# A transformer of four attention and expert layers: batch 0's sum and norm moved ahead of the second head group's keys, and the last expert layers' first rows ahead of the second run's weights

## The chip, the cores and the metric

The kernel runs on one core of a Trainium2 chip. The metric is the device time of one execution, in microseconds (us); the number given for a kernel is the median of its runs.

## The reference, cut to what matters

Eight sublayers in a row, each added to its input: four times an attention over a context and then a layer of experts.

```python
x = x + _L0_xattn_ref(_layernorm(x), ctx_1024, ...)          # x [4, 512, 128], ctx [4, 154, 128]
x = x + _L0_ffn_ref(_layernorm(x), ...)
x = x + _L1_xattn_ref(ctx_1024, ctx_1024, _layernorm(x), mask, ...)   # 16 heads of 8: "second attention"
x = x + _L1_ffn_ref(_layernorm(x), ...)
x = x + _L2_xattn_ref(_layernorm(x), ctx_1024, ...)
x = x + _L2_ffn_ref(_layernorm(x), ...)                       # "third expert layer", top 2 of 8
x = x + _L3_xattn_ref(_layernorm(x), ctx_1024, ctx_1024, ...)
x = x + _L3_ffn_ref(_layernorm(x), ...)                       # "last expert layer", top 2 of 8
```

The second attention and the experts of the last two layers, in short:

```python
k, v, q = keys @ Wk.T, values @ Wv.T, queries @ Wq.T          # per head, 8 wide
attn = softmax(where(mask == 0, -1e20, q @ k.T) / sqrt(128))
x += (attn @ v) @ Wo.T + bo
top_vals, top_idx = top_k(x @ wg, 2); w = softmax(top_vals)   # per token
x += sum over e of w[e] * (act(x @ W1[e]) @ W2[e])            # biases in the last layer
```

## The kernel before

**Streams.** Each engine has a hand-written stream of instructions, and semaphores tie them together. SyncE (SP) issues DMAs, TensorE (PE) multiplies and transposes, ScalarE (ACT) copies and takes exponentials, VectorE (DVE) does maxima, sums and splits, GpSimd (POOL) does adds, powers and scattered DMAs. An engine that waits holds all that stands behind it in its stream. PSUM banks go round in an order given by a list of names (`ring1`).

**Second attention** (`heads1`). There are 4 batches b of 512 tokens (4 tiles of 128) and 4 groups g of 4 heads, so 16 stages `st = 4 g + b`; a stage makes 8 score tiles (`scores(st, m)`, L3109), their maxima on DVE (`maxima`, L2124) and exponentials on ACT (`exps`, L1411). Ahead of a stage stands `queries` (PE L3095, ACT L1401 `q_hi`, DVE L2116 `q_pk`). The keys and values of a group are made by `prep1(g, i)`: i = 0 and 1 are the two halves of the keys (PE L3076, ACT L1394 `kz_hi`, four DVE splits `kz` L2101 each), i = 2 and 3 the values (`vv` L2106, `vr` L2108). Groups 0 and 1 are made up front, groups 2 and 3 in stages 4 to 11, one `prep1` a stage.

The attention's input is the sum that the first expert layer leaves: per batch two results lie in memory and come back by DMA as `acc` and `y_second`. For batch 0, DVE adds them to `x_tok` (L2082, L2085) after ACT has weighted `y_second` (`second_share`, L1441); for batches 1 to 3 POOL does that sum (`add_second`, L1054, L1057) and DVE adds it (L1751). Then DVE takes the norm's statistics (L1699, L1702, L1707 `ln_v`); all of that for one batch is `normal_first(b)`. POOL takes the power (`rstd`, L885), DVE scales (`scale(2, b)`: L1713 `ln_r`, L1716 `xn_tok`), PE transposes (`xT_of`, L2704) and ACT copies (L1165). `idle_products` (L2714) are products of an identity with itself, whose result nobody reads. POOL also adds the output bias to `x_tok` (L1092, four adds) and writes zeros to `blankq`, with which SP fills buffers in memory.

**The last two expert layers** (`region(l)`, l = 2 and 3). Tokens sorted by expert lie in memory and are worked off in 23 runs. Per run k SP asks for the expert's weights (`weights(k)`, two DMAs, L714 and L715) and for the tokens' rows (`rows(k)`, L723); PE turns the rows (`columns(k)`, L2819; ACT copies them, L1212), multiplies with the first weights (`hidden(k)`, L2831) and with the second (`down(k)`, L2844). From run 4 on `weights(k)` waits until `down(k - 4)` is through. In the last layer 14 idle products stand ahead of `columns(0)`.

Of the kernel before, what the change touches and what calls it, by code (L numbers as in the profile page):

```python
# [6 lines left out]
def xattn_moe_stack(nc, t, out):  # L7
# [10 lines left out]
    B, S, D = t["x"].shape  # L18
    SK = t["ctx_1024"].shape[1]
    P = 128  # L20
# [85 lines left out]
    def ring1():  # L106

        names = [("w", 0)] + [("prep", g, i) for g in range(2) for i in range(4)] + [("q", 0)]
        for st in range(NST):
            late, later = 0 < st, 2 <= st  # L110
            names += [("pt", st - 1, 1)] * late + [("prep", st // B + 1, st % B)] * (B <= st < NST - B) + BEHIND1.get((st, "A"), [])
            names += [("pt", st - 1, 2), ("pt", st - 1, 3)] * late + [("o", st - 2)] * later + BEHIND1.get((st, "C"), [])
            names += [("q", st + 1)] * (st + 1 < NST) + [("pt", st - 1, 4)] * late + BEHIND1.get((st, "D"), []) + [("pt", st, 0)]
# [38 lines left out]
    with ExitStack() as ctx:  # L152
# [494 lines left out]
        def _(sp):  # L647
# [56 lines left out]
            def region(l):  # L704
# [145 lines left out]
        def _(pool):  # L850
# [208 lines left out]
            def normalise_heads(l):  # L1059
# [22 lines left out]
                if l == 1:  # L1082
# [7 lines left out]
                    for b in range(B):  # L1090
                        pool.wait_ge(ln_ok, B * 2 + b + 1)
                        pool.tensor_tensor(x_tok[:, tiles(b), :], x_tok[:, tiles(b), :], bo1[:, :].rearrange("p (a d) -> p a d", a=1).broadcast_to([P, TB, D]), ALU.add).then_inc(p_add, 1)  # L1092
                    pool.memset(blankq[:, :, 0:D + 1], 0.0)
                    pool.memset(blankq[:, :, D + 1:D + 2], float(2 * (SPARE + NRUN * RUN))).then_inc(q_blank, 1)
                    for st in range(NST):
# [5 lines left out]
                        pool.tensor_copy(pr1[st % 2][:, :, :, 0:SK - P], pe1[st % 2][:, :, :, P:SK]).then_inc(n_pr, 1)  # L1101
                    return
# [43 lines left out]
        def _(act):  # L1146
# [238 lines left out]
            def heads1():  # L1385
# [69 lines left out]
                exps(0, 1)  # L1455
                xT_of(s, 1)
                exps(0, 2)
# [3 lines left out]
                exps(0, 5)  # L1461
                xT_of(s, 2)
                exps(0, 6)
                exps(0, 7)
                copy_pt(0, 0)
                xT_of(s, 3)
                for st in range(1, NST):
# [3 lines left out]
                    if B <= st < NST - B:  # L1471
# [199 lines left out]
        def _(dve):  # L1671
# [399 lines left out]
            def heads1():  # L2071
# [87 lines left out]
                scale(2, 2, x_tok, True)  # L2159
                normal_first(3)  # L2160
                maxima(0, 2)
                maxima(0, 3)
                maxima(0, 4)
                queries(1)
                maxima(0, 5)
                scale(2, 3, x_tok, True)
                maxima(0, 6)
                maxima(0, 7)
                for st in range(1, NST):
                    maxima(st, 0)  # L2170
                    copy_pt(st - 1, 1)
                    maxima(st, 1)
                    maxima(st, 2)
                    if B <= st < NST - B:
# [503 lines left out]
        def _(pe):  # L2678
# [122 lines left out]
            def region(l):  # L2801
# [261 lines left out]
            def heads1():  # L3063
# [129 lines left out]
                scores(0, 1)  # L3193
                xT_of(s, 1)
                scores(0, 2)
# [3 lines left out]
                scores(0, 5)  # L3199
                xT_of(s, 2)  # L3200
                scores(0, 6)
                transposes(0, 0)
                xT_of(s, 3)
                scores(0, 7)
                for st in range(1, NST):
# [4 lines left out]
                    if B <= st < NST - B:  # L3210
# [399 lines left out]
```

## Time and profile before

| | us |
|---|---|
| median of 3 runs (1235.87 to 1241.44) | 1239.07 |
| the profiled execution's own time | 1240.28 |
| its span | 1238.2 |
| PE busy | 1048.1 (85%) |
| DVE busy | 720.4 (58%) |
| ACT busy | 644.9 (52%) |
| POOL busy | 570.5 (46%) |

The span runs from the first to the last instruction of one execution. Busy time counts computing instructions alone. The profile also follows a chain of work back from the last instruction, at each step to what released it; a time saved on that chain is a time saved, until another chain comes last. The granted clock of PE is given as a share of 2.4 GHz: 0.50 is the lower of its levels, 1.2 GHz.

### The profile page before, as it was taken

The numbers are of one execution on the slowest core, as the hardware profiler recorded it, in microseconds if no ns is written. First come the engines' busy times: TensorE is split into PE (matmuls) and PEld (weight loads), VectorE is DVE, ScalarE is ACT, GpSimd is POOL, SyncE is SP. The second block draws the span as 40 slices with busy tenths as digits, with TensorE's granted clock in tenths as the row PEclk, the third lists the DMA queues.
The fourth block names the chain that finished last, engine by engine and source line by source line (L and its number), as shares of the span: only waits on it lengthen the run. The fifth ranks groups of instructions, "written<-read, shape, count | busy, mean of one in ns | idle before, by whom it ended". The sixth has DMA issues, their size and how long they took to land.

```text
span 1238.2 us, 22097 instructions
## 1 busy us (share of the span) xinstructions
PE 1048.1 (85%) x6764; PEld 801.8 (65%) x6764; DVE 720.4 (58%) x2452; ACT 644.9 (52%) x2117; POOL 570.5 (46%) x920
## 2 busy tenths in 40 slices
PE   4988999759889989779999995676799999954995
PEld 3875889735556667656767664566466777633995
DVE  5575354486676771376767784312876767751444
ACT  2344323338778724258878763222387888730331
POOL 5223665341000152557555656365385555564452
PEclk9986999959999989889999996698899999975997
DMA  3003556588700124100000001363300000013666
GB/s 62 12 26 98 170 171 202 158 150 341 271 1 2 35 67 137 61 19 19 1 19 15 5 4 44 89 182 117 86 19 1 2 1 2 1 37 109 196 205 184
DMA packets 116003, 102.84 MB, mean 83 GB/s; under 512 B 18027, under 2 KB 97571, under 8 KB 115888
## 3 DMA queue, kind: packets, MB, share of 16 engines
q1 hardware_dynamic: 105280, 82.71, 22.9%
q0 software_dynamic: 8448, 17.20, 4.2%
q10 hardware_dynamic: 2160, 1.53, 0.5%
q8 instruction: 56, 0.92, 0.3%
q14 instruction: 59, 0.48, 0.1%
HBM read 65.04 MB, written 36.36 MB: 82 GB/s over the span
## 4 chain that ended last, share of the span: by engine, by line
PE 61%; DVE 15%; issue 6%; ACT 5%; another core or an unknown queue 4%; POOL 4%; DMA 3%; SPq 2%; DVEq 0%; ACTq 0%; POOLq 0%
PE ps L2934 4%; PE ps L2831 4%; PE ps L2739 4%; PE ps L2844 4%; PE ps L2741 4%; PE ps L2740 4%; PE ps L2948 4%; PE ps L3467 3%; PE ps L3471 3%; PE ps L3123 2%; PE ps L2962 2%; PE ps L3480 2%; ACT ex L1294 2%; PE ps L2714 2%
## 5 line engine op out<-in xcount | busy, mean ns | idle before, releaser
L1294 ACT ACTIVATE ex<-ps,nmx 128x154 f32<-128x154 f32 x512 | 194.4, 392 | 70.0 <-DVE nmx L2243 68.5
L1078 POOL TENSOR_TENSOR pp<-ex,rc 128x256 f32<-128x256 f32 x256 | 158.0, 617 | 144.3 <-DVE rc L2248 143.5
L2243 DVE TENSOR_REDUCE nmx<-ps 128x2 f32<-128x308 f32 x256 | 119.5, 469 | 62.2 <-PE ps L2741 61.5
L915 POOL DMA_INDIRECT yq_d<-yq,ids_q x78 | 74.9, 960 | 90.7 <-DVE yq L2001 71.9
L2934 PEld LDWEIGHTS ps<-ident,pp 128*128 128x128 f32 x640 | 74.2, 142 | 56.5 <-POOL pp L1079 49.3
L2739 PE MATMUL ps<-kp,q_s 128*128 128x308 f32 x256 | 95.8, 374 | 13.0 <-ACT ex L1294 10.1
L1294 ACT ACTIVATION_READ_ACCUMULATOR ex<-ps,nmx 128x1 f32 x512 | 105.2, 205 | 0.0
L2934 PE MATMUL ps<-ident,pp 128*128 128x128 f32 x640 | 100.7, 281 | 3.8 <-POOL pp L1079 3.8
L1411 ACT ACTIVATE pe<-ps,nmx 128x154 f32<-128x154 f32 x256 | 84.6, 396 | 27.9 <-DVE nmx L2124 27.0
L885 POOL TENSOR_TENSOR ln_r<-ln_v,mhalf 128x4 f32<-128x4 f32 x32 | 34.7, 1084 | 110.9 <-DVE ln_v L1707 87.5
L2831 PE MATMUL ps<-xc_q,w_q 128*128 128x256 f32 (+1 forms) x276 | 64.5, 375 | 18.6 <-issue 13.3
L2740 PE MATMUL ps<-kp,q_s 128*128 128x308 f32 x256 | 79.3, 310 | 0.0
L2741 PE MATMUL ps<-kp,q_s 128*128 128x308 f32 x256 | 79.2, 309 | 0.0
L2571 DVE SCALAR_TENSOR_TENSOR h_r<-ps,bias_r,g_r 128x256 f32<-128x256 f32 (+1 forms) x92 | 34.6, 437 | 75.0 <-ACT g_r L1569 56.3
L896 POOL DMA_INDIRECT xq_d<-xe,slot_q x64 | 61.9, 968 | 29.2 <-issue 17.5
L2124 DVE TENSOR_REDUCE nmx<-ps 128x2 f32<-128x308 f32 x128 | 58.4, 474 | 26.6 <-PE ps L3110 26.2
L1079 POOL TENSOR_TENSOR pp<-ex,rc 128x52 f32<-128x52 f32 x256 | 71.4, 279 | 0.0
L2948 PE MATMUL ps<-pt_s,vv 128*64 128x512 f32 x256 | 69.0, 618 | 1.4 <-ACT pt_s L1307 1.4
L2001 DVE TENSOR_SCALAR yq<-ps,xq 128x128 f32<-128x128 f32 x78 | 24.3, 346 | 78.1 <-PE ps L2844 42.9
L1212 ACT ACTIVATE xc_q<-ps 128x256 f32<-128x256 f32 (+1 forms) x46 | 16.1, 352 | 101.4 <-PE ps L2819 76.3
L1101 POOL COPY pr<-pe 128x416 f32<-128x416 f32 x16 | 8.6, 538 | 126.8 <-ACT pe L1411 126.8
L2831 PEld LDWEIGHTS ps<-xc_q,w_q 128*128 128x128 f32 x276 | 47.9, 204 | 26.3 <-issue 15.8
(477 smaller groups left out, 2844.2 us busy)
## 6 DMA issues: line engine op xcount, KB each, us to landing
w_r<-in_L_ffn_W SPq DMA_DIRECT2D x69, 256.0 KB
xq_d<-blankq SPq DMA_DIRECT2D x4, 4160.0 KB, 23.9
w_q<-in_L_ffn_W SPq DMA_DIRECT2D x46, 256.0 KB
w_q<-in_L_ffn_w SPq DMA_DIRECT2D x46, 128.0 KB
xq<-xq_d SPq DMA_DIRECT2D x24, 130.0 KB
w_s<-in_L_ffn_W SPq DMA_DIRECT2D x8, 256.0 KB
w_e<-in_L_ffn_W SPq DMA_DIRECT2D x8, 256.0 KB, 5.0
acc<-yq_d SPq DMA_DIRECT2D x8, 256.0 KB, 4.5
```

Of the source, the lines that this page charges most:

```text
L915: pool.indirect_dma_start(yq_d[:, :], bass.IndirectOffsetOnAxis(ap=ids_q[:, c:c + 1], axis=0), yq[k % NY][:, h, :], None).then_inc(q_out[k ...
L1078: pool.tensor_tensor(pp[st % 2][:, m % 4, 2 * j:2 * j + 2, :], w[:, :, 0:P], r.broadcast_to([P, 2, P]), ALU.mult)
L1079: pool.tensor_tensor(pp[st % 2][:, m % 4, 4, :].rearrange("p (h c) -> p h c", h=4)[:, 2 * j:2 * j + 2, 0:SK - P], w[:, :, P:SK], r.broadca ...
L1294: ins = act.activation(ex[:, tt % NEX, j, :], ps[:, tt % 3, j * SK:(j + 1) * SK], ACT.Exp, bias=nmx8[:, tt % 8, j:j + 1], accum_out=sm8[:, ...
L1411: ins = act.activation(pe1[st % 2][:, m % 4, m // 4 * 2 + j, 0:SK], ps[:, tt % 3, j * SK:(j + 1) * SK], ACT.Exp, bias=nmx8[:, tt % 8, j:j ...
L2243: dve.tensor_reduce(nmx8[:, tt % 8, :], ps[:, tt % 3, 0:2 * SK].rearrange("p (h s) -> p h s", h=2), AX.X, ALU.max, negate=True).then_inc(n ...
L2739: mm(bank, w[0], x[0], start=first, stop=False)
L2740: mm(bank, w[0], x[1], start=False, stop=False)
L2741: return mm(bank, w[1], x[0], start=False, stop=last)
L2831: last = mm(ps[:, k % 2 * 2 + c // 2, c % 2 * RUN:c % 2 * RUN + P * TALL[k]], w1_q[k % NQ][:, c * P:(c + 1) * P], xc_q[k % 2][:, 0:P * TAL ...
L2934: last = pe.transpose(ps[:, bank, k * P:(k + 1) * P], pp[st % 2][:, k, c, :], ident[:, :])
L2948: last = mm(ps[64 * i:64 * i + 64, 5 + j, :], vv[g % 2][:, b, 64 * h:64 * h + 64], pt_s[h][:, :], start=True, stop=False)
```

## The change

In the second attention, only the first half of group 1's keys (`prep1(1, 0)`) is still made up front; the other three parts are made in stages 1 to 3, as those of the later groups are in theirs. On DVE batch 0's sum and statistics stand ahead of that first half, and its scaling right behind it; the sums, statistics and scalings of the other batches go down between the maxima of stage 0, the last scaling into stage 1. PE's turning of batches 1 to 3 goes with them, and PE has 12, 3 and 4 idle products around batch 0's turning and queries. POOL's four bias adds go to stages 1 to 4, and the zeros of `blankq` behind stage 0's copy. In the last two expert layers, SP asks for the rows of runs 0 and 1 ahead of the weights of run 1, and PE does `hidden(0)` ahead of `columns(1)`; the last layer has 8 idle products in place of 14.

```diff
@@ ring1
-names = [("w", 0)] + [("prep", g, i) for g in range(2) for i in range(4)] + [("q", 0)]
+names = [("w", 0)] + [("prep", 0, i) for i in range(4)] + [("prep", 1, 0), ("q", 0)]
@@ SP, region(l)
                 weights(0)
-                weights(1)
                 sp.wait_ge(q_xs, 16 * 2 * TB * (B - 1) * (l - 1))
                 rows(0)
                 rows(1)
+                weights(1)
                 weights(2)
@@ POOL, second attention
-                    for b in range(B):
-                        pool.wait_ge(ln_ok, B * 2 + b + 1)
-                        pool.tensor_tensor(x_tok[:, tiles(b), :], x_tok[:, tiles(b), :], bo1...)
-                    pool.memset(blankq[:, :, 0:D + 1], 0.0)
-                    pool.memset(blankq[:, :, D + 1:D + 2], ...).then_inc(q_blank, 1)
                     for st in range(NST):
...
                         pool.tensor_copy(pr1[st % 2]..., pe1[st % 2]...).then_inc(n_pr, 1)
+                        if 1 <= st <= B:
+                            b = st - 1
+                            pool.wait_ge(ln_ok, B * 2 + b + 1)
+                            pool.tensor_tensor(x_tok[:, tiles(b), :], x_tok[:, tiles(b), :], bo1...)
+                        if st == 0:
+                            pool.memset(blankq...)
@@ ACT, heads1
-                for g in range(2):
-                    prep1(g, 0)
-                    prep1(g, 1)
-                for b in range(B):
-                    second_share(b)
+                prep1(0, 0)
+                prep1(0, 1)
+                second_share(0)
+                second_share(1)
+                prep1(1, 0)
+                second_share(2)
+                second_share(3)
@@ DVE, heads1
-                for i in range(4):
-                    prep1(1, i)
                 normal_first(0)
+                prep1(1, 0)
+                scale(2, 0, x_tok, True)
                 normal_first(1)
-                scale(2, 0, x_tok, True)
-                normal_first(2)
-                scale(2, 1, x_tok, True)
                 queries(0)
                 maxima(0, 0)
                 maxima(0, 1)
-                scale(2, 2, x_tok, True)
-                normal_first(3)
+                scale(2, 1, x_tok, True)
                 maxima(0, 2)
                 maxima(0, 3)
+                normal_first(2)
                 maxima(0, 4)
                 queries(1)
                 maxima(0, 5)
-                scale(2, 3, x_tok, True)
+                scale(2, 2, x_tok, True)
                 maxima(0, 6)
+                normal_first(3)
                 maxima(0, 7)
                 for st in range(1, NST):
                     maxima(st, 0)
                     copy_pt(st - 1, 1)
                     maxima(st, 1)
+                    if st == 1:
+                        scale(2, 3, x_tok, True)
                     maxima(st, 2)
-                    if B <= st < NST - B:
+                    if st < NST - B:
                         prep1(st // B + 1, st % B)
@@ PE, region(l)
-                idle_products(2, 0 if l == 2 else 14)
+                idle_products(2, 0 if l == 2 else 8)
                 columns(0)
+                hidden(0)
                 columns(1)
-                hidden(0)
@@ PE, heads1
-                for i in range(4):
-                    prep1(1, i)
+                prep1(1, 0)
+                pe.wait_ge(s_y, NRUN)
+                idle_products(0, 12)
                 xT_of(s, 0)
+                idle_products(0, 3)
                 queries(0)
+                idle_products(0, 4)
                 scores(0, 0)
```

DVE at the start of the second attention. Before (`kz` are keys of group 1, first one half and then the other; `x_tok` L2082 begins batch 0's sum, L1751 those of batches 1 and 2, `xn_tok` is a batch scaled):

```order
L2108 COPY vr_107<-ps 128x4x8
L2101 SCALAR_TENSOR_TENSOR kz_98<-kz_hi_99,neg_lo,ps 32x308 x4
L2101 SCALAR_TENSOR_TENSOR kz_98<-kz_hi_100,neg_lo,ps 32x308 x4
L2106 COPY vv_106<-ps 128x16x8
L2108 COPY vr_108<-ps 128x4x8
L2082 SCALAR_TENSOR_TENSOR x_tok<-acc,r_w,x_tok 128x128 x4
L2085 TENSOR_TENSOR x_tok<-x_tok,y_second 128x512
L1699 BN_STATS ln_st<-x_tok 128x6 x4
L1702 BN_AGGR ln_mv<-ln_st 128x2 x4
L1707 TENSOR_SCALAR ln_v<-ln_mv 128x4
L1751 TENSOR_TENSOR x_tok<-x_tok,acc 128x512
```

And after, up to batch 0's scaling and the start of batch 1's sum:

```order
L2113 COPY vr_107<-ps 128x4x8
L2087 SCALAR_TENSOR_TENSOR x_tok<-acc,r_w,x_tok 128x128 x4
L2090 TENSOR_TENSOR x_tok<-x_tok,y_second 128x512
L1704 BN_STATS ln_st<-x_tok 128x6 x4
L1707 BN_AGGR ln_mv<-ln_st 128x2 x4
L1712 TENSOR_SCALAR ln_v<-ln_mv 128x4
L2106 SCALAR_TENSOR_TENSOR kz_98<-kz_hi_99,neg_lo,ps 32x308 x4
L1718 TENSOR_TENSOR ln_r<-ln_r,row_any 128x4
L1721 TENSOR_SCALAR xn_tok<-x_tok,ln_mv,ln_r 128x128 x4
L1756 TENSOR_TENSOR x_tok<-x_tok,acc 128x512
```

Between the first key split and batch 0's scaling stand four splits now, where eight splits, two copies and two batches' statistics stood. What went down from there shows in stage 1, on DVE after (`nmx` are maxima, `pt_s` the copies of stage 0's turned probabilities):

```order
L2138 COPY pt_s_69<-ps 128x512
L2129 TENSOR_REDUCE nmx<-ps 128x2
L1718 TENSOR_TENSOR ln_r<-ln_r,row_any 128x4
L1721 TENSOR_SCALAR xn_tok<-x_tok,ln_mv,ln_r 128x128 x4
L2129 TENSOR_REDUCE nmx<-ps 128x2
L2106 SCALAR_TENSOR_TENSOR kz_98<-kz_hi_100,neg_lo,ps 32x308 x4
L2129 TENSOR_REDUCE nmx<-ps 128x2
```

Batch 3's scaling and the second half of the keys stand between stage 1's maxima. On SP, at the start of the last expert layer, before (`w_q` are weights, `xq` rows; the loads and ISA rows fetch the expert's and the row's number):

```order
L715 DMA w_q_202<-in_L_ffn_W 128x4x128
L711 TENSOR_LOAD expert_q
L714 ISA
L714 DMA w_q_199<-in_L_ffn_W 128x512
L715 DMA w_q_203<-in_L_ffn_W 128x4x128
L720 TENSOR_LOAD row_q
L723 ISA
L723 DMA xq_206<-xq_d 128x260
```

And after:

```order
L715 DMA w_q_202<-in_L_ffn_W 128x4x128
L720 TENSOR_LOAD row_q
L723 ISA
L723 DMA xq_206<-xq_d 128x260
L720 TENSOR_LOAD row_q
L723 ISA
L723 DMA xq_207<-xq_d 128x260
L711 TENSOR_LOAD expert_q
```

The first rows follow the first run's weights directly, and the second run's weights stand behind the second rows. On PE, there, before (`xq` rows turned, then multiplied with `w_q`):

```order
L2714 MATMUL ps<-ident_bf 128x512 x14
L2819 MATMUL ps<-ident,xq_206 128x128 x2
L2819 MATMUL ps<-ident,xq_207 128x128 x2
L2831 MATMUL ps<-xc_q_220,w_q_198 128x256 x4
L2831 MATMUL ps<-xc_q_221,w_q_199 128x256 x4
```

And after:

```order
L2719 MATMUL ps<-ident_bf 128x512 x8
L2824 MATMUL ps<-ident,xq_206 128x128 x2
L2836 MATMUL ps<-xc_q_220,w_q_198 128x256 x4
L2824 MATMUL ps<-ident,xq_207 128x128 x2
L2836 MATMUL ps<-xc_q_221,w_q_199 128x256 x4
```

The second run's turning moved from ahead of the first run's product to behind it, and six idle products are gone.

## Rows read from the trace of the kernel before

**Rows 1.** The page's chain of work that ended last, by engine.

```profile
PE 61%; DVE 15%; issue 6%; ACT 5%; another core or an unknown queue 4%; POOL 4%; DMA 3%; SPq 2%; DVEq 0%; ACTq 0%; POOLq 0%
```

**Rows 2.** Chain of waits into the second attention: start us, us, what.

```profile
250.46 0.52 DVE kz L2101
...
255.28 1.15 DVE x_tok L2082 x4
...
258.67 0.60 DVE x_tok L1751
...
261.22 0.07 DVE ln_r L1713
...
263.43 1.13 PE ps L2704 x4
...
265.33 2.06 PE ps L3095 x2
...
268.91 0.63 PE ps L3109
```

**Rows 3.** Timeline there: start, us, engine, line, operation, tiles, [idle before <-releaser].

```profile
251.35 2.44 ACT L1441 ACTIVATE y_second<-y_second,r_w 128x128 f32<-128x128 f32 x8
...
258.75 1.42 POOL L885 TENSOR_TENSOR ln_r<-ln_v,mhalf 128x4 f32<-128x4 f32 x1 [3.56 <-DVE ln_v L1707]
...
261.32 2.06 DVE L1716 TENSOR_SCALAR xn_tok<-x_tok,ln_mv,ln_r 128x128 f32<-128x128 f32 x4
...
266.47 1.11 DVE L1716 TENSOR_SCALAR xn_tok<-x_tok,ln_mv,ln_r 128x128 f32<-128x128 f32 x4
...
272.48 1.02 PE L3095 MATMUL ps<-xnT,wP 128*128 128x512 f32 x2
...
278.12 1.02 DVE L1713 TENSOR_TENSOR ln_r<-ln_r,row_any 128x4 f32<-128x4 f32 x1
```

**Rows 4.** Stretches: us, busy PE, PEld, DVE, ACT, POOL, PE's clock, DMA share, GB/s.

```profile
268.91:287.44 18.53, 13.85 (x68) 9.12 (x68) 13.37 (x38) 11.39 (x34) 7.44 (x8) 0.82 0.32 116
295.76:304.56 8.80, 8.61 (x66) 5.09 (x58) 5.89 (x14) 7.58 (x21) 0.54 (x1) 1.00 1.02 407
316.55:327.93 11.38, 9.54 (x68) 5.36 (x60) 8.07 (x18) 8.04 (x23) 0.54 (x1) 0.99 1.02 372
336.62:345.83 9.21, 9.21 (x98) 5.92 (x90) 6.09 (x15) 7.73 (x21) 0.54 (x1) 1.00 0.00 0
...
272.00:273.00 1.00, 1.00 (x6) 0.50 (x4) 0.93 (x3) 0.09 (x1) 0.00 (x0) 0.84 0.00 0
```

**Rows 5.** The same for DVE alone: us, DVE busy, clock, DMA share, GB/s.

```profile
268.11:287.44 19.33, 14.12 (x39) 0.80 0.36 119
```

**Rows 6.** Chain of waits at the start of the third expert layer.

```profile
796.67 0.39 ACT xc_q L1212
...
797.19 3.75 PE ps L2831 x8
800.95 0.43 PE ps L2819 x2
```

**Rows 7.** Chain of waits at the start of the last expert layer.

```profile
1137.48 5.73 PE ps L2714 x14
...
1143.99 3.69 PE ps L2831 x16
1147.69 0.22 PE ps L2819 x2
```

**Rows 8.** Timeline there: the DMA queue of SP, and a use of the first rows.

```profile
1137.33 0.33 SPq L714 DMA_DIRECT2D w_q<-in_L_ffn_W  x1
...
1138.63 1.14 SPq L723 DMA_DIRECT2D xq<-xq_d  x2
...
1142.32 0.16 DVE L1993 SCALAR_TENSOR_TENSOR ids_q<-spare_r,xq 128x2 int32<-128x2 f32 x1 [6.84 <-DMA xq<-xq_d]
```

**Rows 9.** Stretches there, columns as in rows 4.

```profile
1142.00:1143.00 1.00, 1.00 (x4) 0.45 (x3) 0.16 (x1) 0.00 (x0) 0.00 (x0) 0.64 0.93 274
1155.00:1203.00 48.00, 48.00 (x342) 44.94 (x341) 22.27 (x78) 14.49 (x40) 24.56 (x27) 1.00 0.70 209
```

More of the change, by code:

```diff
@@ L106, in ring1 @@
     def ring1():
-        names = [("w", 0)] + [("prep", g, i) for g in range(2) for i in range(4)] + [("q", 0)]
+        names = [("w", 0)] + [("prep", 0, i) for i in range(4)] + [("prep", 1, 0), ("q", 0)]
         for st in range(NST):
             late, later = 0 < st, 2 <= st
-            names += [("pt", st - 1, 1)] * late + [("prep", st // B + 1, st % B)] * (B <= st < NST - B) + BEHIND1.get((st, "A"), [])
+            names += [("pt", st - 1, 1)] * late + [("prep", st // B + 1, st % B)] * (1 <= st < NST - B) + BEHIND1.get((st, "A"), [])
             names += [("pt", st - 1, 2), ("pt", st - 1, 3)] * late + [("o", st - 2)] * later + BEHIND1.get((st, "C"), [])
@@ L1089, in normalise_heads @@
                     rstd(2, 3)
-                    for b in range(B):
-                        pool.wait_ge(ln_ok, B * 2 + b + 1)
-                        pool.tensor_tensor(x_tok[:, tiles(b), :], x_tok[:, tiles(b), :], bo1[:, :].rearrange("p (a d) -> p a d", a=1).broadcast_to([P, TB, D]), ALU.add).then_inc(p_add, 1)
-                    pool.memset(blankq[:, :, 0:D + 1], 0.0)
-                    pool.memset(blankq[:, :, D + 1:D + 2], float(2 * (SPARE + NRUN * RUN))).then_inc(q_blank, 1)
                     for st in range(NST):
@@ L1101, in normalise_heads @@
                         pool.tensor_copy(pr1[st % 2][:, :, :, 0:SK - P], pe1[st % 2][:, :, :, P:SK]).then_inc(n_pr, 1)
+                        if 1 <= st <= B:
+                            b = st - 1
+                            pool.wait_ge(ln_ok, B * 2 + b + 1)
+                            pool.tensor_tensor(x_tok[:, tiles(b), :], x_tok[:, tiles(b), :], bo1[:, :].rearrange("p (a d) -> p a d", a=1).broadcast_to([P, TB, D]), ALU.add).then_inc(p_add, 1)
+                        if st == 0:
+                            pool.memset(blankq[:, :, 0:D + 1], 0.0)
+                            pool.memset(blankq[:, :, D + 1:D + 2], float(2 * (SPARE + NRUN * RUN))).then_inc(q_blank, 1)
                     return
@@ L1455, in heads1 @@
                 exps(0, 1)
+                exps(0, 2)
                 xT_of(s, 1)
-                exps(0, 2)
                 exps(0, 3)
@@ L1461, in heads1 @@
                 exps(0, 5)
+                exps(0, 6)
                 xT_of(s, 2)
-                exps(0, 6)
                 exps(0, 7)
                 copy_pt(0, 0)
-                xT_of(s, 3)
                 for st in range(1, NST):
@@ L1470, in heads1 @@
                     exps(st, 1)
-                    if B <= st < NST - B:
+                    if st == 1:
+                        xT_of(s, 3)
+                    if st < NST - B:
                         prep1(st // B + 1, st % B)
@@ L2172, in heads1 @@
                     maxima(st, 1)
+                    if st == 1:
+                        scale(2, 3, x_tok, True)
                     maxima(st, 2)
-                    if B <= st < NST - B:
+                    if st < NST - B:
                         prep1(st // B + 1, st % B)
@@ L3187, in heads1 @@
                 prep1(0, 3)
-                for i in range(4):
-                    prep1(1, i)
+                prep1(1, 0)
+                pe.wait_ge(s_y, NRUN)
+                idle_products(0, 12)
                 xT_of(s, 0)
+                idle_products(0, 3)
                 queries(0)
+                idle_products(0, 4)
                 scores(0, 0)
                 scores(0, 1)
+                scores(0, 2)
                 xT_of(s, 1)
-                scores(0, 2)
                 scores(0, 3)
@@ L3199, in heads1 @@
                 scores(0, 5)
+                scores(0, 6)
                 xT_of(s, 2)
-                scores(0, 6)
                 transposes(0, 0)
-                xT_of(s, 3)
                 scores(0, 7)
@@ L3209, in heads1 @@
                     scores(st, 1)
-                    if B <= st < NST - B:
+                    if st == 1:
+                        xT_of(s, 3)
+                    if st < NST - B:
                         prep1(st // B + 1, st % B)
```

## The prediction

> **What bounds the kernel now.** I read the chain that ended last, then the chain of waits and the timeline at the three places that the change touches, then stretches of the span. PE makes up 61% of the chain, DVE 15% [rows 1], so an edit pays where PE waits, and costs where it puts something between PE's products. There are three such places.
>
> *Second attention, start.* The chain runs through DVE: it splits all of group 1's keys from 250.46, begins batch 0's sum at 255.28, then batch 1's at 258.67, and only at 261.22 goes on to batch 0's scaling; PE turns batch 0 at 263.43, makes queries at 265.33 and the first scores at 268.91 [rows 2]. PE is at 1.2 GHz meanwhile; one microsecond of 272 to 273 shows the clock on its way up, 0.84 [rows 4]. The following stretch, up to DVE's part of the queries of stage 2 at 287.44 (which stands late in stage 1, so the stretch is nearly two stages), takes 18.53 us with PE busy 13.85 and DVE 13.37 [rows 4]; a plain stage takes 8.80, with PE busy 8.61 [rows 4].
>
> *Third expert layer, start.* PE's chain is ACT's copy (796.67), the eight products of runs 0 and 1 in one piece (797.19, 3.75 us), the next turning [rows 6].
>
> *Last expert layer, start.* 14 idle products fill 1137.48 to 1143.21, the products of runs 0 and 1 stand at 1143.99 to 1147.68 [rows 7]; from 1155 to 1203 PE has no gap (48.00 of 48.00) [rows 9], so what is won or lost before is passed on whole.
>
> **A, second attention: what leaves the front.** Batch 0's sum no longer waits for the eight splits and the value copies (250.46 to 255.28, 4.82 us), nor its scaling for batch 1's sum (258.67 to 261.22, 2.55) [rows 2]. What is late next: ACT weights `y_second` of the first two batches from 251.35 on, 2.44 for both [rows 3], so batch 0's part has landed by then; I put the landing at 250.3, an estimate with 251.35 as its bound. Batch 0's sum and statistics took 3.39 (255.28 to 258.67) [rows 2]; ending with what POOL's adds hold, `ln_v` is there by 254.4. POOL has batch 1's add first, then takes the power, 1.42 [rows 3]; meanwhile DVE does four splits, about 2.2 (half of the 4.36 that eight take of the 4.82). Scaling starts at 256.6 and takes 1.3 to 2.1 [rows 3]: `xn_tok` is ready between 257.9 and 259.0, I take 258.4, against 263.43 before: 5.0 earlier. The added idle products: 12 ahead of the turning cost 12 x 0.41 = 4.9 (5.73/14 = 0.41 each [rows 7]) and end at about 254.3, under that wait. Three ahead of the queries (1.23) cover ACT's copy and its hand-over (265.33 - 263.43 - 1.13 = 0.77 [rows 2]), 0.5 too long; four ahead of the scores (1.64) cover `q_hi` and `q_pk` (268.91 - 265.33 - 2.06 = 1.52), 0.1 too long. So the first scores come 5.0 - 0.6 = **4.4 earlier**, at 264.5. PE's new wait for `s_y` is for a copy long done, and costs nothing.
>
> **A, what comes back.** DVE's work between the first scores and the queries of stage 2 grows by batch 1's scaling (1.3, at 2.06 to 1.11 by what POOL does [rows 3]), batch 2's statistics (2.2, a little under the 2.55 of batch 1) and the second half of the keys (2.2): 5.7. Saved is the hold of `ln_r` at 278.12, 1.02 where 0.15 is usual, beside POOL's three bias adds [rows 3]: 0.9. Does it fit into waits? DVE is busy 14.12 of 19.33 there [rows 5], so 5.2 are waits, but they are of the kind that a DVE stream meets between maxima and PE's next scores, and a stage with one half of keys in it, in the middle of the kernel, is 11.38 against 8.80 [rows 4]: 2.6 longer for 2.2 of DVE work, nothing absorbed. I take no absorption: 5.7 - 0.9 = **4.8 later**. The value parts go into stages 2 and 3; a stage with such a part is 9.21 against 8.80 [rows 4] at most: **0.3 later** for both, PE being full there. The sum of A is 4.4 - 4.8 - 0.3 = **-0.7** (a loss). POOL's bias adds go from a stretch in which POOL sits idle to another; `blankq`'s zeros come behind stage 0's copy, which is about when they came before, since the four adds waited for the last scaling. SP's fills behind them last long past neither.
>
> The moved bias adds could hold DVE elsewhere. The rows show `ln_r` at 1.02 beside them and `xn_tok` at 2.06 beside POOL's sum, at 1.11 without [rows 3]. The Trainium skill ("SBUF — State Buffer", "SBUF: two separate sides") says that DVE's operations with two operands in SBUF and GpSimd share one pair of ports, that one of them has it for a whole instruction and the other stops. By that rule batch 3's scaling in stage 1 could be held once by batch 0's bias add, which would give back the 0.9 and make A -1.6; by the rows the maxima, which read PSUM, go on, and I keep -0.7.
>
> Bounds of A: if the 5.7 fit into stage 0's waits but for the keys' stage (2.6), and PE runs at 2.4 GHz from the turning on (queries 1.02 in place of 2.06, and half of 1.13 [rows 2, 3], 1.6 together), A is 4.4 + 1.6 - 2.6 - 0.3 = +3.1. If the clock stays at 1.2 GHz through stage 0, PE's 13.85 busy at 0.82 become 22.7 at 0.50, 4.2 over the 18.53: A is -4.9.
>
> **B, third expert layer.** `hidden(0)` starts as before, at 797.19. The turning of run 1 now comes behind it and ACT copies after that: 0.43 + 0.39 + 0.16 for hand-over [rows 6] stand on PE's path, where PE before had it under ACT's copy for run 0. That is 1.0 lost; the last part of it falls where the clock rises, which halves the work left: **-0.7**. Rows 0 and 1 are long there, so SP's new order wins nothing here. Bounds: -1.0, and 0 if the weights of a later run are what PE waits for next.
>
> **C, last expert layer.** SP asks for rows 0 at 1137.33 in place of 1138.63 [rows 8], 1.3 earlier. The first use of the rows shows at 1142.32 [rows 8], so they land by 1141.0 at the latest. Eight idle products end at 1137.48 + 8 x 0.41 = 1140.8 [rows 7]. Turning takes 0.43 at the lower clock, copy and hand-over 0.55 [rows 6]: `hidden(0)` starts at 1142.0 in place of 1143.99. The clock rose at about 1142.7 (0.64 over 1142 to 1143 [rows 9]). The eight products of a run take 1.85 at 2.4 GHz (half of 3.69 [rows 7]); 0.7 at the lower clock do 19% of them, the rest ends at 1144.2. Then turning and copy of run 1, 0.22 [rows 7] + 0.55, and `hidden(1)` ends at 1146.8 in place of 1147.69: **+0.9**. Weights of run 1, asked for behind the rows, are needed at 1145.0, over 5 us after that: covered. Bounds: the clock rises only after `hidden(0)`: it ends at 1145.7, `hidden(1)` at 1148.3, -0.6; rows land at 1140.8 and the clock is up at 1142: +1.5.
>
> The rows show only this one rise of the clock there, after 14 idle products without a gap. The Trainium skill ("TensorE: Matmul & The Clock Gate", "Part 1: The HAM clock gate") warns that how many products run slowly at a start differs from run to run. By that rule fewer idle products with a gap behind them could leave `hidden(0)` slow, and C would be the -0.6; by the row it is +0.9.
>
> **Sum.** -0.7 - 0.7 + 0.9 = -0.5: the profiled execution, 1240.28 (span 1238.2, and 2.08 around it that nothing touches), would be 1240.8. The median before stands 1.21 under that execution, so the forecast is **1239.6**: no change that can be told, 0.5% of this kernel (about what a measurement can tell) being 6.2 us. Its own range is A from -2 to +1, B and C half-way to their bounds: 1237.5 to 1242.0.
>
> **Rivals.** *Faster: the waits of stage 0 take the moved work.* For it: 5.2 us of DVE waits [rows 5], and idle products that may have the clock up by the first scores. Against it: the stage with keys, which absorbed nothing [rows 4]. A +3.1, B 0, C +1.5: 4.6 less, 1234.5. *Slower: the clock stays low.* PE now waits between spaced pieces of stage 0 (turning, idle products, queries) and at the starts of both expert layers; if the granted clock stays at 0.50 until stage 1, DVE's work is no longer what counts, and A -4.9, B -1.0, C -0.6 give 6.5 more, 1245.6. It decides from the point where the clock comes up after the old 272 to 279, counted from the first scores some 4 us later than before. Against it: 12 idle products in a row come shortly ahead. *The rows weren't last.* In the last layer the 14 idle products end after the rows are used at 1142.32; if the first rows land late in spite of the new order, `columns(0)` waits for them where idle products stood, C is 0 and the time 1240.5.
>
> **How the numbers follow.** Forecast 0.55, faster rival 0.20, rows not last 0.12, slower rival 0.13. Faster by over 0.5% (under 1232.9) lies beyond the faster rival's price and needs more than it: 0.08. Slower by over 0.5% (over 1245.3) is about half of the slower rival's chance: 0.06. Within: 0.86. The range leaves out part of both rivals: 1234.0 to 1243.5.
>
> **What would show each step.** Right: DVE's first `xn_tok` piece near 256.6, first scores near 264.5, the queries of stage 2 some 0.4 later than 287.44; a gap of about 1 us between the products of runs 0 and 1 in both expert layers; `hidden(0)` of the last layer near 1142 (shifted by what A and B gave). Wrong: the queries of stage 2 several us early (stage 0 absorbed the work), a clock of 0.50 in stage 0's second half, or `hidden(0)` of the last layer not earlier against the end of its route.

## The result, and the profile after

| | before | after |
|---|---|---|
| median, us | 1237.4 (31 runs, 1232.92 to 1246.88) | 1243.14 (31 runs, 1236.76 to 1251.25) |
| ratio to before | | 1.0046 (95% interval 1.0031 to 1.0061) |
| span of the profiled execution, us | 1238.2 | 1241.8 |

The changed kernel is slower by 0.46%, some 5.7 us (3.8 to 7.5 by the interval), a little under the 0.5% that were called no change. The runs of either kernel lie 14 us apart, so one trace against another says little of 6 us: each place that the change touches has to be looked at by itself, in several traces.

The page of the changed kernel, busy time and the chain by engine, answers [rows 1]: nothing in the sums moves.

```profile
PE 1051.2 (85%) x6777; PEld 800.5 (64%) x6777; DVE 719.2 (58%) x2452; ACT 644.6 (52%) x2117; POOL 567.6 (46%) x920
...
PE 61%; DVE 15%; issue 6%; ACT 5%; POOL 4%; another core or an unknown queue 3%; DMA 3%; SPq 2%; DVEq 0%; ACTq 0%; POOLq 0%
```

**Second attention.** The chain of waits of the changed kernel (start, us, what) answers [rows 2]. This execution comes to the place 3.57 us ahead of that of before, by code that is the same; so 3.57 belongs on top when its times are held against before's.

```profile
254.34 0.85 DVE xn_tok L1721 x3
...
255.24 1.12 PE ps L2709 x4
256.36 1.28 PE ps L2719 x3
257.64 1.71 PE ps L3100 x2
259.34 1.70 PE ps L2719 x4
261.04 0.21 PE ps L3114
```

The keys are gone from it; batch 0 is turned at 255.24, 258.81 in before's count, in place of 263.43. Now DVE's timeline in the changed kernel (start, us, engine, line, operation, tiles, what it waited for), the longer waits:

```profile
260.01 0.75 DVE L2121 SCALAR_TENSOR_TENSOR q_pk<-q_hi,neg_lo,ps 128x512 fp32r<-128x512 f32 x1 [2.57 <-ACT q_hi L1403]
...
268.76 0.75 DVE L2121 SCALAR_TENSOR_TENSOR q_pk<-q_hi,neg_lo,ps 128x512 fp32r<-128x512 f32 x1 [1.22 <-ACT q_hi L1403]
...
279.43 0.48 DVE L2129 TENSOR_REDUCE nmx<-ps 128x2 f32<-128x308 f32 x1 [2.22 <-PE ps L3115]
284.70 0.75 DVE L2121 SCALAR_TENSOR_TENSOR q_pk<-q_hi,neg_lo,ps 128x512 fp32r<-128x512 f32 x1 [0.73 <-ACT q_hi L1403]
```

From the first queries to those of stage 2, DVE alone (us, busy, clock, DMA share, GB/s), which answers [rows 5]:

```profile
260.01:284.70 24.69, 18.60 (x57) 0.84 0.57 165
```

DVE has 18.60 us of work there in place of 14.12, and waits 6.1 in place of 5.2. The largest wait is new: 2.22 for a score tile of stage 1, at 279.43. In PE's stream that tile stands behind batch 3's turning, which waits for DVE's scaling, and behind the products of the keys.

**Third expert layer.** Chain of the changed kernel, against [rows 6]:

```profile
795.98 0.39 ACT xc_q L1214
796.37 0.14 issue
796.51 2.05 PE ps L2836 x4
798.55 0.44 PE ps L2824 x2
799.02 0.39 ACT xc_q L1214
799.41 0.14 issue
799.55 2.04 PE ps L2836 x4
```

The four products of run 0 start 0.68 earlier than before, as all around them in this execution; those of run 1 follow after 1.0 for turning, copy and hand-over. And all eight run at 1.2 GHz, as does what follows up to 803.6. Stretches of the changed kernel and then of the kernel before (us, busy PE, PEld, DVE, ACT, POOL, PE's clock, DMA share, GB/s):

```profile
802.00:803.00 1.00, 1.00 (x7) 1.00 (x6) 0.00 (x0) 0.87 (x2) 0.00 (x0) 0.50 0.00 0
803.00:804.00 1.00, 1.00 (x6) 0.95 (x5) 0.24 (x1) 0.00 (x0) 0.00 (x0) 0.69 0.00 0
```

```profile
801.00:802.00 1.00, 1.00 (x9) 1.00 (x8) 0.00 (x0) 0.59 (x2) 0.00 (x0) 0.81 0.00 0
802.00:803.00 1.00, 1.00 (x7) 0.89 (x7) 0.63 (x3) 0.28 (x1) 0.00 (x0) 1.00 0.00 0
```

The clock rises in the microsecond from 803 and not in that from 801. Counted from the end of what stands ahead of the region (794.73, and 795.42 before), that is 8.9 us after it in place of 6.0: 2.1 us are lost up to the fifth run's products in this pair of traces.

**Last expert layer.** Chain of the changed kernel, against [rows 7], where the idle products start 2.10 later (1139.58 against 1137.48):

```profile
1139.58 3.52 PE ps L2719 x8
1143.11 0.44 PE ps L2824 x2
...
1143.57 0.39 ACT xc_q L1214
1143.96 0.14 issue
1144.10 3.75 PE ps L2836 x8
1147.85 0.44 PE ps L2824 x2
...
1148.32 0.39 ACT xc_q L1214
1148.71 0.14 issue
1148.85 1.97 PE ps L2836 x8
```

The first run's products come 4.52 after the start of the idle products, where they came 6.51 after it: 2.0 us earlier. But they take 3.75 for eight, where sixteen took 3.69, and the stretches (columns as above) say why:

```profile
1147.00:1148.00 1.00, 1.00 (x5) 0.59 (x3) 0.11 (x1) 0.00 (x0) 0.00 (x0) 0.50 0.94 307
1148.00:1149.00 1.00, 0.43 (x3) 0.18 (x2) 0.77 (x2) 0.68 (x3) 0.00 (x0) 0.82 1.01 334
```

The clock is at 0.50 until 1148.4, 8.8 after the idle products began; before it rose 5.2 after [rows 9]. The second run's products end at 1150.81, 11.2 after that start, where they ended 10.2 after it.

### The profile page after: what moved, and what is told of

Same layout as the page of the kernel before. It is cut to its first block, busy times and chain, and to the rows that moved or that the text cites. A ratio compares the mean times of both kernels' runs of the same rounds, so it can differ in the third digit from the quotient of the medians.

```text
span 1241.8 us, 22123 instructions
## 1 busy us (share of the span) xinstructions
PE 1051.2 (85%) x6777; PEld 800.5 (64%) x6777; DVE 719.2 (58%) x2452; ACT 644.6 (52%) x2117; POOL 567.6 (46%) x920
## 4 chain that ended last, share of the span: by engine, by line
PE 61%; DVE 15%; issue 6%; ACT 5%; POOL 4%; another core or an unknown queue 3%; DMA 3%; SPq 2%; DVEq 0%; ACTq 0%; POOLq 0%
PE ps L2836 4%; PE ps L2939 4%; PE ps L2744 4%; PE ps L2849 4%; PE ps L2746 4%; PE ps L2745 4%; PE ps L2953 4%; PE ps L3476 3%; PE ps L3480 3%; PE ps L3128 3%; PE ps L3489 2%; PE ps L2967 2%; ACT ex L1296 2%; PE ps L3277 2%
## 5 line engine op out<-in xcount | busy, mean ns | idle before, releaser
L2836 PEld LDWEIGHTS ps<-xc_q,w_q 128*128 128x128 f32 x276 | 48.7, 209 | 30.6 <-issue 19.8
```

Source lines behind the costliest of these rows:

```text
L2836: last = mm(ps[:, k % 2 * 2 + c // 2, c % 2 * RUN:c % 2 * RUN + P * TALL[k]], w1_q[k % NQ][:, c * P:(c + 1) * P], xc_q[k % 2][:, 0:P * TAL ...
```

## The experiments

Three distances are read in each trace: **A**, from DVE's first split of keys to DVE's part of the queries of stage 5 (in the kernel before 244.13 to 316.55); **B** and **C**, from the end of what stands ahead of the region (795.42 in the third expert layer; the start of the idle products, 1137.48, in the last) to the first product of the fifth run. They are worked out from the timelines, one trace for each run; ratios are to the kernel before on the same chip.

| run | ratio (95% interval) | A | B | C | clock up, after C's start |
|---|---|---|---|---|---|
| before | | 72.4 | 10.7 | 19.5 | 5.2 |
| after | 1.0046 (1.0031 to 1.0061) | 72.8 | 12.8 | 20.5 | 8.8 |
| e1 second attention alone | 1.0023 (1.0000 to 1.0046) | 74.3 | 8.4 | 19.7 | 5.7 |
| e2 third layer alone | 1.0014 (0.9996 to 1.0032) | 71.8 | 9.4 | 19.4 | 4.8 |
| e3 last layer alone | 0.9994 (0.9975 to 1.0012) | 72.0 | 9.9 | 20.5 | 9.2 |
| e4 last layer, both turned | 0.9990 (0.9965 to 1.0014) | 72.0 | 9.9 | 17.9 | 3.2 |
| e5 as e1, no idle products | 1.0037 (1.0019 to 1.0055) | 74.8 | 8.4 | 19.2 | 4.5 |
| e6 as e1, keys in a wait | 1.0019 (0.9997 to 1.0041) | 73.3 | 8.4 | 20.0 | 5.4 |
| e7 before, 8 idle products | 0.9997 (0.9979 to 1.0016) | 71.8 | 8.6 | 18.9 | 3.8 |
| e8 after, gaps filled | 1.0035 (1.0014 to 1.0056) | 74.3 | 9.9 | 18.5 | 4.1 |
| e9 after, again | 1.0073 (1.0049 to 1.0098) | 73.6 | 9.4 | 20.8 | 8.9 |
| e10 after, both turned | 1.0012 (0.9990 to 1.0034) | 74.0 | 10.4 | 18.9 | 5.6 |
| e11 as e4, again | 0.9975 (0.9953 to 0.9996) | 72.9 | 10.6 | 17.4 | 2.6 |
| e12 as e1, scores first | 1.0013 (0.9992 to 1.0034) | 72.2 | 8.4 | 19.8 | 2.8 |

**e1, e2, e3: one part each.** e1 takes the second attention's part (DVE, ACT, PE, POOL) and leaves both expert layers as before. e2 and e3 take the kernel before and

```diff
@@ SP, region(l)
                 weights(0)
-                weights(1)
+                if not (l == 2):
+                    weights(1)
                 sp.wait_ge(q_xs, 16 * 2 * TB * (B - 1) * (l - 1))
                 rows(0)
                 rows(1)
+                if l == 2:
+                    weights(1)
@@ PE, region(l)
                 columns(0)
-                columns(1)
-                hidden(0)
+                if l == 2:
+                    hidden(0)
+                    columns(1)
+                else:
+                    columns(1)
+                    hidden(0)
```

for e2, and the same with `l == 3` and with 8 idle products in the last layer for e3.

> The second attention's part alone, with both expert layers as before. Theory one (the loss lies at the starts of the expert layers, where PE's clock comes up later): the same as the kernel before within 1 us, since the first scores come 4.4 us early and the moved work gives 4.8 to 5.3 back. Rival (the loss lies in the second attention): slower than before by 3 to 6 us.

> The third expert layer's part alone: rows ahead of the second weights, and the first run's products ahead of the second run's turning. Theory one: slower than before by 2.1 us, with the clock at 0.50 for some 2 us longer than before after the first products start. Rival (only turning and copy, which stand on PE's path, cost): slower by 0.7 to 1.0 us, and the clock comes up as long after the first products as before. Rival two (the second attention alone): no change.

> The last expert layer's part alone: rows ahead of the second weights, 8 idle products in place of 14, first run's products ahead of the second run's turning. Theory one: the first products start 2 us earlier, the clock stays at 0.50 through all of them, and the run is 1 us slower than before. Rival (the clock comes up as in before): 0.9 us faster. Rival two: no change.

By time, the second attention costs 2.8 us (0 to 5.7), which is nearer to the rival than to "within 1 us"; the third layer 1.7 (-0.5 to 3.9); the last -0.7 (-3.1 to 1.5), a number that tells no sign. The traces tell more. A is 74.3 in e1. In e3, C is 20.5 with the clock up 9.2 after the start, just as in the changed kernel (20.5, 8.8): the expected 1 us, in the place where it was expected, though the timed runs don't resolve it. In e2 the clock was up already when PE came to the third layer, so the trace of e2 shows what the new order costs without it. Chain of waits of e2:

```profile
787.80 0.39 ACT xc_q L1215
...
788.33 1.10 PE ps L2834 x4
789.43 0.23 PE ps L2822 x2
...
789.69 0.39 ACT xc_q L1215
...
790.22 1.10 PE ps L2834 x4
```

The four products of run 1 start 1.89 after those of run 0. In e1, whose third layer is as before and also met the clock up, the eight stand in one piece:

```profile
795.79 1.97 PE ps L2836 x8
797.75 0.22 PE ps L2824 x2
```

B is 8.4 there and 9.4 in e2, and 9.4 again in e9, where the clock was up too: 1.0 for turning and copy on PE's path. The changed kernel's own trace, where the clock came up 2.9 later than in before, lost 2.1. Both theories on the third layer are therefore half right: 1.0 with the clock up, and about as much again in the one trace of the new order in which it was down.

**e4 and e11: the last layer's rows first and 8 idle products, PE's order as before.** SP has e3's edit; PE, on the kernel before:

```diff
-                idle_products(2, 0 if l == 2 else 14)
+                idle_products(2, 0 if l == 2 else 8)
                 columns(0)
                 columns(1)
                 hidden(0)
```

> The last expert layer alone, with rows ahead of the second weights and 8 idle products, but both runs' turnings ahead of the first products, as before. Theory one (a gap in PE's work between turning and products, and between the products of the two runs, holds the clock back): the products of both runs stand in one piece, the clock comes up within them, and the run is 1 to 1.5 us faster than before. Rival (six idle products fewer hold the clock back, whatever the order): the clock stays at 0.50 for 3 us or more of these products, and the run is the same or up to 1 us slower.

> The kernel before with the last expert layer's rows first, 8 idle products and PE's order as before, once more. Theory one (rows and products come earlier and the gap stays shut): 1 to 2 us faster than the kernel before, the fifth set of products at 17.5 to 19 after the start of the idle products. Rival (the one profile had its clock early by chance): no faster than the kernel before, fifth set at 19 to 20.

C falls to 17.9 and 17.4; the clock is up 3.2 and 2.6 after the start. Six idle products fewer don't hold it back. But the order behind them has no part in that: the clock came up while PE was still on the idle products (not within the products of the runs, as expected), and up to there e3, whose clock came up at 9.2, had given PE the same work. In these two traces an early clock, which may be chance, and PE's order can't be told apart; e10, below, is the trace that can. The second time it is faster by 0.25% (0.04 to 0.47), 3.1 us, the first time by 1.2 with an interval on both sides of none. This is the one version here that was once measured ahead of before by more than its interval. PE's timeline in e11, and the stretch in which its clock rose (columns as above):

```profile
1136.96 3.19 PE L2717 MATMUL ps<-ident_bf 128*128 128x512 bf16 x8
1140.04 0.77 PE L2822 MATMUL ps<-ident,xq 128*128 128x128 f32 x4
1141.05 4.07 PE L2834 MATMUL ps<-xc_q,w_q 128*128 128x256 f32 x16 [0.24 <-ACT xc_q L1215]
```

```profile
1139.00:1140.00 1.00, 1.00 (x4) 0.30 (x2) 0.00 (x0) 0.00 (x0) 0.00 (x0) 0.69 0.83 227
```

Sixteen products in 4.07, with the clock up all along, are more than the 3.69 of before [rows 7]: the chain of e11 names what comes last now, the second run's weights, which its new place on SP brings later.

```profile
1138.95 4.13 DMA w_q<-in_L_ffn_W
...
1143.12 1.99 PE ps L2834 x8
```

**e7: fewer idle products alone.** Only `14` became `8` in the kernel before.

> The kernel before with 8 idle products in place of 14 in the last expert layer and nothing else; rows still behind the second weights. With rows asked for first, the first turning followed the idle products at once, 3.3 us after their start. Theory one (the order on SP brings the rows earlier by about the 1.3 us of the second weights' issue): here the first turning waits for the rows and starts 4.3 to 4.9 us after the idle products' start. Rival (the rows were there anyway): it starts at 3.3 again.

The first turning starts 4.9 after the idle products' start, and waits; PE's timeline in e7:

```profile
1126.39 3.59 PE L2714 MATMUL ps<-ident_bf 128*128 128x512 bf16 x8
1131.32 0.44 PE L2819 MATMUL ps<-ident,xq 128*128 128x128 f32 x2 [1.34 <-DMA xq<-xq_d]
1132.07 0.44 PE L2819 MATMUL ps<-ident,xq 128*128 128x128 f32 x2 [0.31 <-DMA xq<-xq_d]
```

With rows first it started 3.1 to 3.5 after it, right behind the idle products. So SP's new order brings the rows at least 1.4 us earlier: that half of the change does what it says. The trace shows one thing more: the clock came up here while PE stood idle in that wait (columns as above).

```profile
1130.00:1130.30 0.30, 0.00 (x0) 0.00 (x0) 0.00 (x0) 0.00 (x0) 0.00 (x0) 0.51 0.75 250
1130.30:1131.00 0.70, 0.00 (x0) 0.00 (x0) 0.00 (x0) 0.00 (x0) 0.00 (x0) 1.00 1.00 312
```

So not every gap at this place holds the clock back: this one, 1.34, is longer than the 0.56 for copy and hand-over in the changed kernel.

**e8: the gaps filled.** On the changed kernel:

```diff
                 columns(0)
+                idle_products(2, 2)
                 hidden(0)
                 columns(1)
+                idle_products(2, 2)
```

> The changed kernel with two idle products behind each of the first two turnings of both expert layers, where PE waits for ACT's copy. Theory one (the gaps hold the clock back): in the last layer the clock comes up within 6 us of the idle products' start, in place of 8.8 to 9.2, the third run's products start at 11 to 12.3 in place of 13.1, and the whole is 1 to 3 us faster than the changed kernel, that is 3 to 4.5 slower than the kernel before. Rival (only turning and copy on PE's path cost): the third run's products at 13.1 or later, and nothing won.

The clock is up 4.1 after the start in place of 8.8 to 9.2, while PE is on the added products that stand where the gap was, and C is 18.5 in place of 20.5 to 20.8, with the turning and the copy of run 1 still on PE's path. The ratio, 1.0035, lies 1.4 us under that of the changed kernel, on another set of runs; the intervals overlap.

**e9 and e10: the changed kernel again, and with PE's order of before.** e10 puts `columns(0)`, `columns(1)`, `hidden(0)` back in both layers and keeps all else, SP's new order and the 8 idle products too.

> The changed kernel once more, on the chip and beside the runs of the next two. Theory one (second attention 0.8 to 2.3, third expert layer 1 to 2, last expert layer 1 us of loss by the places in the profiles): 3 to 6 us slower than the kernel before; first key split to queries of stage 5 in 72.8 to 74.3, the fourth run's first products (fifth set) of the last layer 20.5 after the start of the idle products. Rival (the loss is a matter of the chip on which it was first timed): within 2 us of the kernel before.

> The changed kernel, but in both expert layers PE turns the rows of both runs ahead of the first products, as before; rows first and 8 idle products stay. Theory one (PE's order in the expert layers costs 2 to 3 us by the gap and the clock): 2 to 4 us faster than the changed kernel, at 0 to 2 us slower than the kernel before. Rival (the second attention holds the whole loss): the same as the changed kernel.

On one chip the changed kernel is 0.73% (0.49 to 0.98) behind before, 9.0 us where 3 to 6 were expected, and e10 0.12% (-0.10 to 0.34): the two lines put back take away most of the loss. By the places I expected 2 to 4 us of it and the ratios say 7.6, with some 3 us of uncertainty on each; the traces of the two differ by 1.9 in C, and in B it is e10's that is longer, by 1.0 (the clock was up in e9 and not in e10). What the rest of the 7.6 is, if it isn't chance, no trace here shows; the two can't, since e9's trace is of the fastest of its seven runs (1240.29, median 1246.52) and e10's of the slowest of its twelve (1243.72, median 1239.64). For the clock e10 is the fair comparison. PE's timeline in it:

```profile
1139.93 3.59 PE L2719 MATMUL ps<-ident_bf 128*128 128x512 bf16 x8
...
1143.46 1.21 PE L2824 MATMUL ps<-ident,xq 128*128 128x128 f32 x4
...
1144.71 4.11 PE L2836 MATMUL ps<-xc_q,w_q 128*128 128x256 f32 x16
```

The eight idle products take 3.59 as in the changed kernel, so the clock is as low when they end. Then turnings and products follow in one piece, and the clock is up at 5.6 and not at 8.8 to 9.2; C is 18.9. That is one trace.

**e5, e6, e12: the second attention.** All three are e1 with one edit. e5 drops the 19 idle products (and, by its edit, four more that stand far ahead, at 91.5 us in e1, so its ratio is not of the 19 alone). e6 makes the second half of the keys up front after all, on DVE in the wait of 2.57 at 260.01. e12 lets PE make a score tile of stage 1 ahead of the turning and the keys:

```diff
@@ e6, DVE (and the like on PE, ACT)
                 normal_first(1)
+                prep1(1, 1)
                 queries(0)
@@ e12, PE, stage 1
                     if st == 1:
+                        scores(st, 2)
                         xT_of(s, 3)
...
-                    scores(st, 2)
+                    if st != 1:
+                        scores(st, 2)
```

> The second attention's part alone, without its 19 idle products. In the profiles so far DVE goes from its first split of keys to the queries of stage 5 in 71.8 to 72.4 us in the old order and in 72.8 and 74.3 in the new one. Theory one (DVE's moved work comes back between the maxima, the idle products matter little): 72.8 to 74.3 again, the first queries about 0.5 us earlier (19.0 after the first split in place of 19.5). Rival (the idle products hold up the clock, or cost time themselves): 1 us or more off that, to either side.

> The second attention's part alone, but the second half of group 1's keys is made up front after all: on DVE behind batch 1's statistics, where DVE waited 2.57 us for the first queries, on PE and ACT right behind the first half. Theory one (DVE's moved work costs in stages 0 and 1 what it takes): the first queries stay within 0.5 us of 19.5 after the first split, stage 1 loses the four splits, and the queries of stage 5 come at 70.5 to 72.0, some 2.3 us earlier than with the part alone. Rival (stages 0 and 1 are held by PE's clock and PE's own work, not by DVE): the queries of stage 5 come at 72.8 to 74.3 again.

> The second attention's part alone, but in stage 1 PE makes the third score tile ahead of batch 3's turning and the keys, behind which it stood. In the profiles of the changed order DVE waits there for that tile, 2.22 us (changed kernel) and 2.84 (the part alone). Theory one (that new wait is what the second attention loses over the forecast): the wait falls under 1 us, the queries of stage 5 come 72.0 to 73.0 after the first split (73.8 on average before this edit, 72.2 in the old order), and the run is within 2 us of the kernel before. Rival (the wait only moves to the next tiles, since the turning and the keys still stand in PE's stream): the queries of stage 5 at 73.5 to 74.5 again.

e5: A is 74.8, half a microsecond over the expected 72.8 to 74.3, and the first queries come 19.4 after the first split, about as in e1 (19.6). The idle products bring the first scores neither earlier nor later by more than 0.2; the half microsecond that they were thought to cost isn't there. e6: A is 73.3, 1 us under e1 but in the range of the five traces of the part as it is (72.8, 74.3, 74.3, 73.6, 74.0; mean 73.8). The four splits left stage 1 and 2.3 us were expected of that; at most half of it came, so DVE's amount of work is not all that counts.

e12: A is 72.2, which is the mean of the old order (72.4, 71.8, 72.0, 72.0, 71.8, 72.9). DVE's timeline in e12, at the place of the wait of 2.22:

```profile
279.55 2.17 DVE L2106 SCALAR_TENSOR_TENSOR kz<-kz_hi,neg_lo,ps 32x308 fp32r<-32x308 f32 x4 [1.71 <-ACT kz_hi L1396]
```

The wait for the score tile is gone; one of 1.71 for the keys took its place, so it did not fall under 1 us, but the whole is 1.6 shorter than the mean of the part. The run is 0.13% (-0.08 to 0.34) behind before, which can't be told from none, nor from e1's 0.23%. And a rival stands against the 1.6: PE's clock, which differs between the traces of the part. From the first queries to those of stage 2, in e1 and in e9 (columns as for the changed kernel above):

```profile
261.37:287.44 26.07, 18.61 (x58) 0.73 0.70 169
```

```profile
259.68:285.17 25.49, 18.61 (x57) 0.80 0.69 172
```

The work is the same, and the time is longer where the clock is lower: 26.07 at 0.73 (25.5 in e8 and e10, also at 0.73), 25.49 at 0.80, 24.69 at 0.84 in the changed kernel. Whether the clock makes the waits or the waits the clock, these traces don't say. e12 had 0.85 and took 24.20. Against the one trace with a like clock, the changed kernel's, it gains 0.5 there and 0.6 in A (72.2 against 72.8). So PE's order in stage 1 is a part of what the second attention loses, by this one trace 0.6 to 1.6; what the rest is, is not shown. e6 had 0.72: against the three traces at 0.73 (e1, e8, e10; A 74.0 to 74.3) it is 0.7 to 1.0 us better, still under half of the 2.3.

## Why the prediction was right, and where it wasn't

The time, 1243.14, lies in the range, near its upper end, and "no change that can be told" holds by a hair: 0.46% is under 0.5%, but the interval excludes none. That the time lies in the range is luck in part: the range was put round 1239.07, the median of three runs, and ends 4.4 above it, while the 5.7 are counted from 1237.4, the median of 31. (The forecast's "own range" comes out as 1237.2 to 1241.8 when its terms are added, not 1237.5 to 1242.0.) The forecast was 0.5 us slower; measured are 5.7. By the three distances the loss is 1.6 in A (73.8 less 72.2), 1.2 in B (12.8, 9.4 and 9.4 against a mean of 9.4 over ten traces of the old order), 1.0 in C (mean 20.6 against 19.6 over six traces of the old order with 14 idle products): 3.8, at the lower end of 3.8 to 7.5. The rest stays open.

**A, the front: right, to 0.2 us, by errors that cancel.** First `xn_tok` at 253.05, 256.62 in before's count (256.6 forecast); first scores at 260.81, 264.38 in before's count (264.5 forecast): 4.5 earlier. On the way `ln_v` was there at 253.17 in before's count, 1.2 ahead of the forecast 254.4, and POOL took the power only after its second add, at 254.50; PE turned batch 0 at 258.81 and not at 258.4; and of the 0.6 for idle products 0.1 showed (5.57 from turning to scores, 5.48 before).

**A, what comes back: mis-sized.** The term was 4.8, DVE's waits staying as they were. From the first queries to those of stage 2 the changed order takes 24.7 to 26.1 in five traces (after, e1, e8, e9, e10; mean 25.4), against 19.3 in before and 19.6 to 20.7 in five others of the old order (mean of the six 19.8): 5.6 on the means. The work was right (18.60 - 14.12 = 4.5 against 4.8); the waits were not unchanged but about 1 us longer (0.9 in the changed kernel's trace, 6.1 against 5.2). The step that failed is "nothing absorbed" as the worse end: moved work can also make a new wait, here 2.22 (2.84 in e1) for a tile that PE has behind batch 3's turning. The 0.3 for stages 2 and 3 was 0.5. The hold of batch 3's scaling, which was weighed and left out, did not come: `ln_r` took 0.15 and `xn_tok` 1.11 there, at 275.91.

**B: sign right, size short.** Turning and copy on PE's path are 1.0 (e2 against e1), as worked out. The step that failed is that its last part "falls where the clock rises, which halves the work left": in the changed kernel's trace the clock rose 2.9 later than before and made it 2.1; with the clock up by the first products (e2, e9) it is the whole 1.0.

**C: sign wrong.** The rows came as early as said (e7), `hidden(0)` 2.0 earlier, 4.52 after the idle products' start, as said. The step that failed is the clock: it was taken to rise where it rose before, 5.2 after that start, and rose 8.8 to 9.2 after it in all three traces (after, e3, e9). The lower bound, -0.6, was worked out for this; it measured -1.0, and 0.2 of the difference is the second turning, which runs slowly too. That PE's order put the rise off is shown by e10, where the clock was as low at the end of the same eight idle products and came up at 5.6, with e8 (gap filled, 4.1) beside it: one trace each. e4 and e11 don't bear on it, since their clock was up before PE came to where the orders part. Whether it is the gap as such is not shown: in e7 the clock rose within a longer one. The Trainium skill ("TensorE: Matmul & The Clock Gate", "Part 1: The HAM clock gate") says that the number of slow products at a start differs from run to run. So it is here, within one order: the clock rose at 2.6, 3.2 and 5.6 in e11, e4 and e10, which give PE the same work there, and at 2.8 to 5.7 with 14 idle products. The 8.8 to 9.2 lie outside of that in three traces of three.

**The rivals.** "Slower: the clock stays low" had 0.13, with 4.9 of its 6.5 us in the second attention. There the clock did not stay at 0.50 until stage 1: over DVE's stretch it was 0.84 in the changed kernel, 0.73 in e1 and 0.80 in e9, against 0.80 in before [rows 5]. Within the new order the time goes with it, though (e12, above). In the expert layers the rival's numbers, -1.0 and -0.6, were the nearer ones. "The rows weren't last" is refuted by the changed kernel, where the first turning follows the idle products at once, and by e7, "the waits of stage 0 take the moved work" by every trace of the part.

## What to carry to other kernels

A reorder that starts the first product earlier by putting the next input's preparation behind it opens a gap in a stream that was closed. Here that cost more than it gave: 1.0 us in the third layer with the clock up, and in the last layer a C of 20.5 to 20.8 with the first product 2.0 earlier, against 18.9 in e10 with both preparations ahead. So keep the preparations together, or fill the gap. Before work is moved into a stage with idle engines, look at what stands in whose stream behind it: the cost is the work and a new wait, not the work less the old wait. With runs that lie 14 us apart, a sum of three terms of 1 us is read from distances within several traces, and from traces in which PE's clock was alike.

## What was not expected of the hardware

The same unchanged code at the start of the third expert layer took 8.4 to 10.7 us up to the fifth run's products in nine traces, by whether the clock was up by about the first products (8.4 in four of them) or rose some 6 us after the end of what stands ahead (10.6 and 10.7). Two microseconds at each such start, in kernels that differ elsewhere, may be a good part of what separates single runs; no run here tests that.
